# A LayerNorm sweep with statistics three groups ahead, rings of four and another order of the x loads

**Profiler page.** One profiled execution on the slowest core, in us unless ns is written; L12 is line 12 of the kernel. 1 busy time (PEld: TensorE's weight loads), 2 busy tenths in 40 slices (PEclk: granted clock), 3 DMA queues, 4 the chain that ended last, 5 costly groups with the idle time before them and its releaser, 6 DMA issues.

```text
span 2752.3 us, 104469 instructions; the slowest of 8 cores (2733.2 to 2752.3 us)
## 1 busy us (share of the span) xinstructions
PE 2436.6 (89%) x48023; PEld 1427.6 (52%) x48107; DVE 798.7 (29%) x1257; ACT 2244.6 (82%) x2698; POOL 105.6 (4%) x112
## 2 busy tenths in 40 slices
PE   4899788999899989999999989889898988877898
PEld 2455444556555656555555555555555554443443
DVE  4566663121121212212121111111111110116665
ACT  3333566999899989999999999999999999984553
POOL 1000001000000000000000000000000020002100
PEclk9999999999999999999999999999999999998999
DMA  9420786231231232132034122312311262010101
GB/s 219 105 63 17 210 268 211 84 120 49 80 109 57 79 88 78 49 120 69 26 125 148 49 79 94 87 49 94 117 49 69 95 126 49 3 59 5 62 39 54
DMA packets 69625, 244.38 MB, mean 89 GB/s; under 512 B 21828, under 2 KB 28100, under 8 KB 52808
## 3 DMA queue, kind: packets, MB, share of 16 engines
q1 hardware_dynamic: 31496, 185.10, 19.6%
q0 software_dynamic: 36256, 52.43, 8.6%
q10 hardware_dynamic: 1440, 0.16, 0.1%
HBM read 214.61 MB, written 41.94 MB: 93 GB/s over the span
## 4 chain that ended last, share of the span: by engine, by line
PE 45%; ACT 44%; DVE 4%; issue 3%; DMA 3%; another core or an unknown queue 0%; POOL 0%; ACTq 0%; DVEq 0%; POOLq 0%
ACT Pr L1147 43%; PE PS L888 8%; PE PS L867 8%; PE PS L923 7%; PE PS L703 4%; PE PS L897 3%; PE PS L687 3%; PE PS L996 2%; PE PS L1005 2%; PE PS L986 2%; PE PS L961 1%; DMA wkq<-w_qk 1%; DVE bst L330 1%; DMA v_d<-vst 1%; PE PS L671 1%
## 5 line engine op out<-in xcount | busy, mean ns | idle before, releaser
L1147 ACT ACTIVATE Pr<-PS 128x912 bf16<-128x912 f32 x2304 | 1922.0, 971 | 91.5 <-PE PS L867 91.1
L867 PE MATMUL PS<-qT,kT 64*128 64x228 bf16 x9216 | 714.2, 262 | 135.0 <-ACT Pr L1147 127.0
L888 PE MATMUL PS<-Pr,Vp 128*32 128x228 bf16 x18432 | 753.9, 264 | 20.9 <-ACT Pr L1147 11.9
L867 PEld LDWEIGHTS PS<-qT,kT 64*128 64x128 bf16 x9216 | 322.0, 94 | 590.3 <-ACT Pr L1147 505.5
L897 PE MATMUL PS<-Pr,f 128*32 128x228 bf16 x9216 | 623.1, 259 | 5.3 <-issue 5.3
L888 PEld LDWEIGHTS PS<-Pr,Vp 128*32 128x32 bf16 x18432 | 403.4, 95 | 178.3 <-issue 147.2
L923 PE MATMUL PS<-xTg,wkq 128*32 128x512 bf16 (+1 forms) x4704 | 311.0, 371 | 22.2 <-DMA wkq<-w_qk 16.3
L486 DVE TENSOR_SCALAR kT<-PS,bqk_s 128x512 bf16<-128x512 f32 x112 | 84.1, 751 | 696.5 <-PE PS L923 696.5
L897 PEld LDWEIGHTS PS<-Pr,f 128*32 128x32 bf16 x9216 | 252.5, 98 | 8.4 <-issue 8.1
L506 DVE RECIPROCAL vd<-PS 128x228 f32<-128x228 f32 x72 | 114.0, 1583 | 198.3 <-PE PS L932 198.3
L923 PEld LDWEIGHTS PS<-xTg,wkq 128*32 128x32 bf16 x4704 | 120.9, 96 | 76.0 <-issue 31.8
(11 more groups left out here) (146 smaller groups left out, 1600.0 us busy)
## 6 DMA issues: line engine op xcount, KB each, us to landing
xTg<-xT_d SPq DMA_DIRECT2D x112, 1024.0 KB, 4.9
Vp<-x_k SPq DMA_DIRECT2D x12, 2048.0 KB, 14.7
xT_d<-xTg SPq DMA_DIRECT2D x16, 1024.0 KB, 8.5
v_d<-vst POOLq DMA_DIRECT2D x32, 512.0 KB, 6.1
Vp<-v_d POOLq DMA_DIRECT2D x32, 512.0 KB, 9.1
kT<-x_k SPq DMA_DIRECT2D x4, 2048.0 KB, 15.8
E<-x_k SPq DMA_DIRECT2D x3, 2048.0 KB, 12.9
y<-Vp SPq DMA_DIRECT2D x12, 512.0 KB, 2.6
```

Of the source, the lines that this page charges most:

```text
L867: m = e.matmul(PS[:, o:o + CW], kT[64 * h:64 * h + 64, k0:k0 + 128], qT[64 * h:64 * h + 64, qs:qs + CW], start=True, stop=True, tile_posit ...
L888: m = e.matmul(PS[32 * q:32 * q + 32, 3072:3072 + CW], Vp[:, v0 + 32 * q:v0 + 32 * q + 32], Pr[:, a:a + CW], start=(t == 0 and kb == 0), s ...
L1147: a = e.activation(out=Pr[:, 912 * (i % 6):912 * (i % 6) + 912].rearrange("p (h m) -> p h m", h=2), in_=bank(2 * (i % 3), 2).rearrange("p ...
```

**Timings so far.**

| | before |
| --- | --- |
| median of 3 runs | 2755.75 us (2752.7 to 2804.9) |
| profiled execution, its own time | 2753.91 us |
| span of its slowest core (core 4) | 2752.3 us |
| cores | 2733.2 to 2752.3 us, clock 0.981 to 0.986 |
| PE busy | 2436.6 us (89%) |
| ScalarE (ACT) busy | 2244.6 us (82%) |
| VectorE (DVE) busy | 798.7 us (29%) |
| sweep | up to 460.2 us; its iterations 5 to 15 from 312.7 us |
| DMA | 244.38 MB, mean 89 GB/s |

**Computes.**

```python
x = x + attn(layernorm(x))     # the LayerNorm and the projections of it: the sweep
x = x + ffn(layernorm(x))
# in attn:
v = x @ w_v + b_v              # 1024 x 1024
wqk = x @ w_wqk + b_wqk        # windowed q and k, windows of 64, 16 heads of 64
qk = x @ w_qk + b_qk           # global q and k
wout = softmax(wq wk^T / 8 + w_bias) @ v      # inside each window
out = softmax(q k^T + g_bias) @ v             # over all 8192 tokens
return (wout + out) @ w_out + b_out
```

**Modification.**

- VectorE takes the statistics of group g+3 in iteration g, from iteration 7 on; iteration 5 still takes group 7, and iteration 6 takes group 8 beside its evictions and group 9 in one piece behind them. The scaling factors and roots of these groups move with the statistics.
- `mv`, `sd`, `rs` and `nm` get room for four groups instead of two.
- x of groups 0 to 7 goes through slots 0 and 1, and 8 to 15 through slots 2, 3, 0, 1. Loads 8 and 9 are issued ahead of load 7.
- A store of transposed x (group q) is issued behind the load of group q+3 instead of q+2.
- The loads of V for the first two pairs wait for groups 14 and 15 to be normalized, as their buffer now holds those.

```diff
--- before.py
+++ after.py
@@ -88,6 +88,10 @@
 NSU = SU[16]
 
 FILL = ((12, 13, 14), (15, 16, 17), (18, 19), (20,), (21,), (22,), (23,), (24,), (25,), ())
+
+
+
+LOOK = {5: (7,), 6: (8, 9)}
 
 
 def v2_store(p, g):
@@ -147,10 +151,10 @@
         wb1 = en(nc.sbuf_tensor("wb1", [128, 1], F32))
         hm = en(nc.sbuf_tensor("hm", [128, 1], F32))
         bst = en(nc.sbuf_tensor("bst", [128, 24], F32))
-        mv = en(nc.sbuf_tensor("mv", [128, 20], F32))
-        sd = en(nc.sbuf_tensor("sd", [128, 10], F32))
-        rs = en(nc.sbuf_tensor("rs", [128, 10], F32))
-        nm_ = en(nc.sbuf_tensor("nm", [128, 10], F32))
+        mv = en(nc.sbuf_tensor("mv", [128, 32], F32))
+        sd = en(nc.sbuf_tensor("sd", [128, 16], F32))
+        rs = en(nc.sbuf_tensor("rs", [128, 16], F32))
+        nm_ = en(nc.sbuf_tensor("nm", [128, 16], F32))
         rl = en(nc.sbuf_tensor("rl", [128, 32], F32))
         PS = en(nc.psum_tensor("PS", [128, 4096], F32))
         PS16 = PS.bitcast(BF16)
@@ -204,7 +208,7 @@
         XS = (Vpf[:, 0:4096], Vpf[:, 4096:8192], Ef[:, :], kTf[:, 4096:8192])
 
         def x_slot(g):
-            return g % 2 if g < 4 else g % 4
+            return g % 2 if g < 8 else (g + 2) % 4
 
         def x_use(g):
             return sum(1 for q in range(g) if x_slot(q) == x_slot(g))
@@ -256,23 +260,21 @@
             for j in range(4):
                 e.dma_start(out=x_blk(0, j), in_=g_["x_k"][128 * j:128 * (j + 1), :]
                             ).then_inc(s_x0[j], 16)
-            for g in range(1, NG):
-                if g >= 2:
-
-                    before = max(q for q in range(g) if x_slot(q) == x_slot(g)) if x_use(g) else None
-                    if before is not None:
-                        e.wait_ge(s_nm, 4 * (before + 1))
-                    else:
-                        e.wait_ge(s_um, SU[4])
+            for g in (1, 2, 3, 4, 5, 6, 8, 9, 7, 10, 11, 12, 13, 14, 15):
+                if g in (8, 9):
+                    e.wait_ge(s_um, SU[4])
+                elif g >= 2:
+                    e.wait_ge(s_nm, 4 * (max(q for q in range(g) if x_slot(q) == x_slot(g)) + 1))
                 e.dma_start(out=XS[x_slot(g)].rearrange("p (j m) -> p j m", j=4),
                             in_=g_["x_k"][512 * g:512 * (g + 1), :].rearrange("(j p) m -> p j m", p=128)
                             ).then_inc(s_x[x_slot(g)], 16)
-                if g >= 2:
-                    q = g - 2
+
+                for q in {3: (0,), 4: (1,), 5: (2,), 6: (3,), 7: (4, 5), 10: (6, 7)}.get(
+                        g, (g - 3,) if g > 10 else ()):
                     e.wait_ge(s_xe, 4 * (q + 1))
                     e.dma_start(out=xT_d[q], in_=xTg[:, 4096 * (q % 2):4096 * (q % 2 + 1)]
                                 ).then_inc(s_xs[q % 2], 16)
-            for q in (14, 15):
+            for q in (13, 14, 15):
                 e.wait_ge(s_xe, 4 * (q + 1))
                 e.dma_start(out=xT_d[q], in_=xTg[:, 4096 * (q % 2):4096 * (q % 2 + 1)]
                             ).then_inc(s_xs[q % 2], 16)
@@ -321,8 +323,8 @@
             if j == 0:
                 if g > 0:
                     e.wait_ge(s_x[x_slot(g)], 16 * (x_use(g) + (0 if x_slot(g) == 0 else 1)))
-                if g >= 2:
-                    e.wait_ge(s_nm, 4 * (g - 1))
+                if g >= 4:
+                    e.wait_ge(s_nm, 4 * (g - 3))
             if g == 0:
                 e.wait_ge(s_x0[j], 16)
             c = 3 * (4 * g + j)
@@ -330,7 +332,7 @@
                 e.bn_stats(out=bst[:, 6 * h:6 * h + 6], in_=x_blk(g, j)[:, 512 * h:512 * (h + 1)]
                            ).then_inc(s_ln, 1)
             e.wait_ge(s_ln, c + 2)
-            e.bn_aggr(out=mv[:, 8 * (g % 2) + 2 * j:8 * (g % 2) + 2 * j + 2],
+            e.bn_aggr(out=mv[:, 8 * (g % 4) + 2 * j:8 * (g % 4) + 2 * j + 2],
                       in_=bst[:, 0:12].rearrange("p (s k) -> p s k", s=2)).then_inc(s_ln, 1)
             e.wait_ge(s_ln, c + 3)
             if j == 3:
@@ -338,7 +340,7 @@
 
         def vector_rstd(e, g):
 
-            c = 4 * (g % 2)
+            c = 4 * (g % 4)
             e.wait_ge(s_sd, g + 1)
             e.reciprocal(out=rs[:, c:c + 4], in_=sd[:, c:c + 4]).then_inc(s_rs, 1)
             e.wait_ge(s_rs, 2 * g + 1)
@@ -466,17 +468,21 @@
                             in1=rl[:, 0:32].rearrange("p (c t) -> p c t", c=8), op=AL.mult
                             ).then_inc(s_lnm, 1)
             for j in range(4):
-                vector_stats(e, g + 2, j)
-            vector_rstd(e, g + 2)
+                vector_stats(e, 6, j)
+            vector_rstd(e, 6)
             for g in range(NOWN + 1, NG):
                 u0 = SU[g]
+                ahead = LOOK.get(g, (g + 3,) if g + 3 < NG else ())
                 for j in range(4):
                     vector_v(e, u0 + j, g, j, 0, False)
-                    if g + 2 < NG:
-                        vector_stats(e, g + 2, j)
+                    for a in ahead[:1]:
+                        vector_stats(e, a, j)
                 vector_k(e, u0 + 4, g)
-                if g + 2 < NG:
-                    vector_rstd(e, g + 2)
+                for a in ahead[1:]:
+                    for j in range(4):
+                        vector_stats(e, a, j)
+                for a in ahead:
+                    vector_rstd(e, a)
 
         def vector_unit(e, u):
             p, kind, g, j = UNIT_OF[u]
@@ -1052,7 +1058,7 @@
 
 
         def scalar_norm(e, g, j):
-            b, c = 4 * g + j, 4 * (g % 2) + j
+            b, c = 4 * g + j, 4 * (g % 4) + j
             if j == 0:
                 e.wait_ge(s_rs, 2 * (g + 1))
             if b >= 2:
@@ -1137,8 +1143,8 @@
                     if j < 3:
                         scalar_norm(e, g + 1, j + 1)
                     scalar_xt(e, g + 1, j)
-                if g + 2 < NG:
-                    scalar_root(e, g + 2)
+                for a in LOOK.get(g, (g + 3,) if g + 3 < NG else ()):
+                    scalar_root(e, a)
 
         def scalar_attention(e):
             for i in range(NP * TPP):
@@ -1292,14 +1298,14 @@
                     pool_slices(e, 1)
                 if g == 13:
 
-                    e.wait_ge(s_nm, 4 * 13)
+                    e.wait_ge(s_nm, 4 * 15)
                     e.wait_ge(s_vs[0], 16 * 8)
                     e.wait_ge(s_vs[1], 16 * 8)
                     pool_vload(e, 0, (0, 1, 2))
             e.wait_ge(s_vs[0], 16 * 10)
             e.wait_ge(s_vs[1], 16 * 10)
             pool_vload(e, 0, (3,))
-            e.wait_ge(s_nm, 4 * 14)
+            e.wait_ge(s_nm, 4 * 16)
             pool_vload(e, 1)
             for p in range(NP - 1):
                 if p >= 1:
```

**Effect.** New time over old: 0.9945, so faster.

The changed kernel takes 2742.51 us (median of 6 runs, lowest 2740.72). The ratio to the kernel before is 0.9945, 95% interval 0.9925 to 0.9965, so 0.55% or about 15 us less (10 to 21 us), faster but within 2%. The profiled execution took 2742.33 us itself; its slowest core (again core 4) spans 2740.7 us against 2752.3, and all cores lie between 2726.2 and 2740.7 us. In some executions (2896.64 and 2909.76 us here) the cores of one die or of both show a lower granted clock, whatever the kernel; ratios, intervals and comparisons leave these out.

A forecast was written before the change was run, and what follows sets the result against it. A chain through all engines was taken to bound the sweep's last groups; gains of some 8, about 3 and 3.9 us against 6.8 us summed to about 8, less 1 to 2 for late loads: 2749 us, range 2739 to 2760.

The forecast's parts named there:

- The loop and what closes it: Sweep's last groups: a chain through all engines bounds; only the root-to-normalization wait goes, 1.30 us, elsewhere 1.02; about 12 us remain.
- The clock: Sweep's last groups: if PE's shorter idle keeps the clock up, slow iterations shorten by their 1.4 us too.
- Iteration 6: Gets the second set of statistics in one piece, four blocks of 1.70 us, 6.8 us, in front of both roots.
- iterations 7 and 9 to 12: Sweep's last groups: these give some 8 us through the shorter loop and the clock staying up.
- Iterations 8 and 13: Iteration 8 (16.67 us before) gives about 3 us; iteration 13, free of statistics, 3.9 (14.36 to 10.45).
- Late loads: Loads of x, wanted about 15 us after issue, land in 12.9 to 17.9 us; 1 to 2 us taken back.
- a way to a slower kernel: VectorE, blocked on late loads, holds up evictions by 2 us an iteration beside the 6.8 us; 2763 us; chance 0.01 slower.
- The start of the sweep: No term in the forecast, which dealt with the sweep's last groups and called attention untouched.
- the last groups: Iterations 5 to 13, 127.2 us before: about 8 us saved in sum, 1 to 2 us taken back for late loads.

**Why the prediction was right in its range and off in its parts.**

Iteration g is the stretch of the sweep in which PE projects group g of 512 tokens. The main cause of the 0.55% is that the sweep ends earlier: PE's first score matmul comes at 446.5 us instead of 457.8 (means of the eight cores, one profiled execution each), and the attention and tail behind it take no less time than before (core 4: 2752.3 - 460.2 = 2292.1 us, after 2740.7 - 447.0 = 2293.7). Of these 11.3 us, 4.2 were gained before iteration 5, 7.4 in iterations 5 to 13, and 0.3 lost behind them. Three parts of the change made them: stores of transposed x that stand later at the start of the sweep (4.2 us), statistics three groups ahead (4.1 us net), and the other slots and orders in iterations 5 to 13 (3.2 us).

- **The loop and what closes it: right.** The forecast was that the chain from the last statistics over root, normalization, transposes, v matmuls and evictions keeps bounding an iteration, that only the wait for reciprocal and negated mean goes, and that about 12 us remain. The changed kernel shows 11.55 to 11.77 us with the same chain in iterations 8 to 12 of the cores that do not wait for x. Its pieces on core 4, from the chain of waits:

```profile
381.15 0.04 ACT sd L1101
...
381.36 1.23 ACT qT L1066
382.59 0.35 issue
382.94 0.61 PE PS L677 x8
383.54 1.74 PE PS L693 x8
...
385.38 0.75 DVE vst L359
386.13 1.20 DVE bst L332 x2
...
392.29 0.22 DVE mv L335
```

  Reciprocal and negated mean are gone from it; the root is still in it, since ScalarE runs it ahead of the next normalization. With only the statistics put back to two groups ahead, the kernel took 4.1 us more in this stretch, 121.5 against 117.3 us, so this part of the change is worth 4.1 us net, with the longer iteration 6 already taken off.
- **The clock: right.** The forecast was that a shorter idle of PE would keep the clock up and save the 1.4 us of every other iteration as well. Before, iterations 6 to 13 of core 4 alternate between a granted clock of 1.00 and 0.88 (part of such an iteration runs at the lower of the two levels, 1.2 instead of 2.4 GHz), behind waits of PE for the first normalization of 2.1 to 2.5 us and once 5.5; after, all from iteration 8 on show 1.00, behind waits of 0.7 to 1.2 us. The same holds on four more cores. On the other three PE again waited 2.0 to 2.5 us in four iterations because x came late, and in three of these the clock fell to 0.85 to 0.87. With 1.4 us of ScalarE work put back into the loop by running one normalization twice, two of five iterations of core 4 fell to 0.88 again (on one other core three), and the five took 10.2 us more where 7 would be the added work alone. "TensorE: Matmul & The Clock Gate" of the Trainium skill, section "HAM oscillation — how this bites in real kernels", describes idle between bursts of matmuls that brings the half clock back again and again. In the Trainium skill's example PE idles longer, waiting for DMA, and the clock falls in every pass. The granted clock here agrees in kind only: waits of 2.1 to 2.5 us came before its falls, and it fell in some passes and not in others.
- **Iteration 6: right, but not complete.** The second set of statistics was forecast at 6.8 us and costs 6.96 (19.65 against 12.69). What was left out is what it does to the next one: PE sat idle 9.07 us for the normalization, and the granted clock of iteration 7 is 0.77. The transposes and the first v matmuls run at about half the rate, 3.41 us for eight v matmuls that take 1.74 us later on:

```profile
346.10 1.01 PE PS L677 x8
347.11 3.41 PE PS L693 x8
```

  So iteration 7 lasts 13.66 us and not 11.6, about 2 us given back. The forecast had iterations 7 and 9 to 12 of core 4 together at some 8 us, and they gave 8.4, but by luck: iteration 7 gave 0.7 where about 2.4 was in the sum, and the other four gave 7.7 where about 6.2 was.
- **Iterations 8 and 13: sized too low.** On core 4 iteration 8 gave 5.1 us (16.67 to 11.55), not 3, because the wait of 5.4 us for a store of v did not return. As a mean of the cores, most of which had no such wait, it gave 2.9 (14.43 to 11.55). Iteration 13 of core 4 gave 4.6 (14.36 to 9.72), not 3.9.
- **Late loads: the cost came, a gain beside it was missed.** The forecast took 1 to 2 us back because loads of x would be issued only about 15 us before their use. VectorE did wait for x: from iteration 8 on 4.1 us on core 2, 2.9 on core 3 and 1.9 on core 5. These three took 121.5, 118.1 and 118.5 us for iterations 5 to 13, the other five 116.1 as a mean, which makes 1.2 us over all eight. Core 4, which set the time, was hardly touched. The forecast also named a way to a slower kernel, 2763 us, with VectorE held up by 2 us in every iteration; it did not come.

  What the forecast had no term for is that the other slots and orders also gain. With the statistics kept two groups ahead, and slots, rings and orders changed, the stretch took 121.5 us as a mean of the cores, 3.2 less than before. Before, cores 4 and 7 waited 5.4 and 4.8 us for a store of v and core 5 waited 4.5 us for x in `E`; in that run no core waited for a store of v, and none more than 1.3 us for x. The five cores of before without such a wait took 123.7 us, so the waits are worth about 1.0 of the 3.2. Most of the other 2.2 go with the clock: in that run three of the iterations 6 to 13 fell below full clock on every core, before it was four or five, and a slow one takes about 1.4 us more. Why the pattern shifted is open. Group 6 now comes through a slot that is free early (its load was issued at 233.7 us instead of 288.4), which may be why the waits went; this is argued and not shown, and how the 3.2 us divide between slots and orders was not tried. The later stores of groups 0 to 2 are not the cause: alone, in the kernel before, they left the stretch at 125.1 us. The stores of groups 4 and up moved too, and were not tried alone.
- **The start of the sweep: missed.** The prediction read the change as one of the last groups only. But storing transposed x one load later also moves the stores of groups 0 and 1. Before, they were issued at 40.6 and 58.2 us; after, that of group 0 at 52.2 and that of group 1 at 119.9 us. In between PE waits for the second half of the window weights, with the DMA engines busy all the time. That wait fell from 11.7 to 7.1 us (means of the cores). The kernel before with nothing but the stores of groups 0 to 2 moved was 3.9 us faster (ratio 0.9986, 0.9975 to 0.9997), with a wait of 6.5 us; the changed kernel with the early stores put back waited 12.2 us, and its iteration 5 started 5.1 us later. "DMA: Bandwidth & Descriptors" of the Trainium skill, section "Queues, rings and completion order", says that each DMA engine takes turns packet by packet between the queues that have work. By that, a store of SyncE's queue slows GpSimd's weight loads though they were issued long before. The runs agree with the delay, 5.1 us of waiting with and without these stores in either kernel; they do not show the turns themselves.

In sum: the last groups were forecast at about 8 us, less 1 to 2 for late loads, and gave 7.4 as a mean of the cores (11.1 on core 4, from whose rows the forecast was made and whose wait for a store of v had been the longest), of which 3.2 came from slots and orders that had no gain in the sum. The other 4.2 us are from a stage that was not looked at. That is why 2749 us was forecast and 2742.5 measured. It lies inside the stated range of 2739 to 2760 us because that range was wide, and low in it because about a third of the gain came from the start of the sweep.

**What to carry to other kernels.**

Moving a producer one iteration ahead removes only those links of the loop that the program order does not tie to it: here the root stayed in, ahead of the normalization on the same engine, and 11.6 us remained of 12.7 to 14.3. It also takes slack away elsewhere: the faster loop made three of eight cores wait for x, where the same loads kept up with the slower one. When a diff touches the order of a DMA queue, go through every transfer that it shifts, also those in stages that the change was not made for; the cheapest 4 us of this one lay at 60 us, not at 350. And price idle of PE beside a loop with the granted clock of the window behind it: 1.43 us more in the chain cost 1.2 to 3.1 us an iteration, 2.0 as a mean.

**What the runs showed of the hardware.**

- 1.4 us more of idle in a loop of 11.6 us lowered the granted clock in some iterations only (1.00, 0.88, 1.00, 1.00, 0.88 in a row on core 4), and each of those cost another 1.65 us. The waits of PE were 2.4 to 2.5 us in all five.
- 9.07 us of idle gave a clock of 0.77 over the next 13.66 us, about 2 us lost behind the idle itself.
- Stores of 1 MB issued from SyncE at 40.6 and 58.2 us, while weights issued from GpSimd before 23 us were still landing, held the last of these back by 5.1 us as a mean of the cores, in both kernels in which it was tried, against the first store at 52 us and the second behind the wait.
